# Computing 45 of 81 Gaussian taps and reordering the set-up of a two-stage convolution kernel

### What is the reference?

```python
x = x + _L0_conv_ref(_gn(x), L0_conv_weight, L0_conv_bias)
x = x + _L1_conv_ref(_gn(x), L1_conv_w_in, ...)      # 1x1, FFT filter, 7x7 depthwise, 1x1

# inside _L0_conv_ref
a = c * c * sx2 + s * s * sy2
b = c * s * (sx2 - sy2)
d = s * s * sx2 + c * c * sy2
det = a * d - b * b
ia, ib, id_ = (d / det, -b / det, a / det)
q = ia * (xx * xx) + 2.0 * ib * (xx * yy) + id_ * (yy * yy)   # xx, yy = -4 .. 4
ker = jnp.exp(-0.5 * q)
ker = ker / jnp.sum(ker, axis=(-2, -1), keepdims=True)
out = conv(x, ker, padding 4) + bias
```

### What was edited?

The Gaussians are computed for the first five rows of taps only (45 of 81), and taps of rows 5 to 8 are read from the mirrored row backwards; the sum for the normalisation is twice the first 36 plus the last nine. GpSimd clears the small buffers and `x_hi` first, waits until VectorE has finished six small operations, and then clears `toep`, `x_lo` and `z`. Half of the statistics of image 0 moves ahead of the normalisation. VectorE places every fourth block in place of every second one. The first combination is made before the others, each rounded half and each `taps_lo` follows its combination, and the transforms of the image stand between them.

```diff
@@ -22,6 +22,7 @@
 
 B, C, H, W = 16, 32, 96, 96
 K9, PAD9 = 9, 4
+GTAPS = K9 * (PAD9 + 1)
 C2, PATCH = 64, 8
 K7, PAD7 = 7, 3
...
@@ -257,21 +259,25 @@
         lw = xb[:, 0, 0:1, :].rearrange("p a (o t) -> p (a o) t", t=3)
         small = x1[:, 1, 0:8, :].rearrange("p a w -> p (a w)")[:, 0:18 * C].rearrange("p (k o) -> p k o", o=C)
         grid = xbn[:, 0, :, :].rearrange("p a n -> p (a n)")[:, 0:3 * K9 * K9].rearrange("p (k t) -> p k t", k=3)
-        gtmp = room[:, 0:K9 * K9 * C].rearrange("p (t o) -> p t o", o=C)
+        gtmp = room[:, 0:GTAPS * C].rearrange("p (t o) -> p t o", o=C)
         toep = pix[:, :, :].rearrange("p k n -> p (k n)")[:, 0:4 * K9 * P].rearrange(
             "p (b d m) -> p b d m", b=4, d=K9)
         toep_room = room[:, 0:3 * K9 * P].rearrange("p (b d m) -> p b d m", b=3, d=K9)
         toep_parts = [(toep[:, 1], 2.0 / 3.0), (toep_room[:, 0], 2.0 / 3.0), (toep_room[:, 2], -8.0 / 3.0),
                       (toep_room[:, 1], -8.0 / 3.0), (toep[:, 2], 4.0), (toep[:, 3], 1.0)]
-        gauss = zside[:, :, :, :, :].rearrange("p r a c n -> p (r a c n)")[:, PC * PX:PC * PX + K9 * K9 * C].rearrange("p (t o) -> p t o", o=C)
-        g9 = gauss.rearrange("p (y x) o -> p y x o", y=K9)
+        gauss = zside[:, :, :, :, :].rearrange("p r a c n -> p (r a c n)")[:, PC * PX:PC * PX + GTAPS * C].rearrange("p (t o) -> p t o", o=C)
+        g9 = gauss.rearrange("p (y x) o -> p y x o", y=PAD9 + 1)
         x1_flat = x1[:, :, :, :].rearrange("p i a w -> p i (a w)")
         win_in = yg[:, 0:C2]
         CONSTS = 16 * (2 * R + 5 + 3 * BANDS)
 
         toep_blocks = [(slice(C * yi, C * yi + C), b, yo, R * (b - 1) + yi - yo + PAD9)
                        for yi in range(R) for b in range(NB) for yo in range(R) if 0 <= R * (b - 1) + yi - yo + PAD9 < K9]
-        toep_shares = {"dve": toep_blocks[0::2], "act": toep_blocks[1::2]}
+        toep_shares = {"dve": toep_blocks[0::4], "act": [t for j, t in enumerate(toep_blocks) if j % 4]}
+
+        def tap_row(q, tap):
+
+            return g9[q, tap, :, :] if tap <= PAD9 else g9[q, K9 - 1 - tap, ::-1, :]
 
         @block.sync
...
@@ -300,7 +306,7 @@
             for c in range(2):
                 sp.dma_start(bdw_col[PX * c:PX * c + PX, :],
                              b_dw[c:c + 1, :].broadcast_to([PX, C2 // 2])).then_inc(const_loads, 16)
-            sp.wait_ge(zeroed, 7)
+            sp.wait_ge(zeroed, 2)
             for q in range(BANDS):
                 sp.dma_start(win_in[C * q:C * q + C, :], w_in).then_inc(const_loads, 16)
...
@@ -377,13 +383,14 @@
 
         @block.gpsimd
         def _(pool):
+            pool.memset(win[:, :, :], 0.0).then_inc(zeroed, 1)
+            pool.memset(wout[:, :, :, :], 0.0).then_inc(zeroed, 1)
+            pool.memset(minus_half[:, :], -0.5).then_inc(zeroed, 1)
             pool.memset(x_hi[:, :, :, :].bitcast(F32), 0.0).then_inc(zeroed, 1)
+            pool.wait_ge(setup_dve, 6)
+            pool.memset(toep, 0.0).then_inc(zeroed, 1)
             pool.memset(x_lo[:, :, :, :].bitcast(F32), 0.0).then_inc(zeroed, 1)
             pool.memset(z[:, :, :, :, :], 0.0).then_inc(zeroed, 1)
-            pool.memset(win[:, :, :], 0.0).then_inc(zeroed, 1)
-            pool.memset(wout[:, :, :, :], 0.0).then_inc(zeroed, 1)
-            pool.memset(toep, 0.0).then_inc(zeroed, 1)
-            pool.memset(minus_half[:, :], -0.5).then_inc(zeroed, 1)
 
             def mix_inner(i, s):
...
@@ -533,14 +540,15 @@
             act.wait_ge(zeroed, 7)
             act.wait_ge(gauss_ready, 1)
             for q, b, yo, tap in toep_shares["act"]:
-                nc.scalar.activation(toep[q, (2, 0, 3)[b], :, C * yo:C * yo + C], g9[q, tap, :, :], ACT.Copy).then_inc(toep_copied, 1)
-            for a in range(2):
-                split_high(0, a, True)
-            act.wait_ge(setup_dve, 32)
+                nc.scalar.activation(toep[q, (2, 0, 3)[b], :, C * yo:C * yo + C], tap_row(q, tap), ACT.Copy).then_inc(toep_copied, 1)
             for j, (source, scale) in enumerate(toep_parts):
-                nc.scalar.activation(taps_hi[:, j], source, ACT.Copy, scale=scale).then_inc(setup_act, 1)
-            for a in range(2, AHEAD):
-                split_high(0, a, True)
+                if j < AHEAD - 1:
+                    split_high(0, j, True)
+                act.wait_ge(combined, min(j + 1, 4))
+                if j >= 4:
+                    act.wait_ge(toep_copied, len(toep_blocks))
+                nc.scalar.activation(taps_hi[:, j], source, ACT.Copy, scale=scale).then_inc(rounded, 1)
+            split_high(0, AHEAD - 1, True)
             act.wait_ge(const_loads, CONSTS)
             for q in range(BANDS):
...
@@ -602,10 +623,10 @@
             link(v.tensor_tensor(k(17), k(10), k(14), ALU.mult))
 
 
-            taps = [P, K9 * K9, C]
+            taps = [P, GTAPS, C]
 
             def term(j):
-                return (grid[:, j, :].unsqueeze(2).broadcast_to(taps), k(15 + j).unsqueeze(1).broadcast_to(taps))
+                return (grid[:, j, 0:GTAPS].unsqueeze(2).broadcast_to(taps), k(15 + j).unsqueeze(1).broadcast_to(taps))
 
             link(v.tensor_tensor(gtmp, *term(0), ALU.mult))
             link(v.tensor_tensor(gauss, *term(1), ALU.mult))
@@ -617,15 +638,13 @@
             link(v.tensor_tensor(gtmp, gtmp, gauss, ALU.add))
 
             dve.wait_ge(setup_act, 3)
-            link(v.tensor_reduce(k(0), gauss.rearrange("p t o -> p o t"), AX.X, ALU.add))
-            link(v.reciprocal(k(1), k(0)))
+            stats1(0, 0, range(3))
+            link(v.tensor_reduce(k(0), gauss[:, 0:K9 * PAD9, :].rearrange("p t o -> p o t"), AX.X, ALU.add))
+            link(v.tensor_reduce(k(2), gauss[:, K9 * PAD9:GTAPS, :].rearrange("p t o -> p o t"), AX.X, ALU.add))
+            link(v.scalar_tensor_tensor(k(3), k(0), 2.0, k(2), ALU.mult, ALU.add))
+            link(v.reciprocal(k(1), k(3)))
             v.tensor_tensor(gauss, gauss, k(1).unsqueeze(1).broadcast_to(taps), ALU.mult).then_inc(gauss_ready, 1)
 
-
-            def group_mean(gn, st, counted, n, mean):
-                dve.wait_ge(counted, n)
-                v.memset(gn[:, 8:9], 0.0)
...
@@ -798,8 +809,8 @@
                 v.scalar_tensor_tensor(here, inv_ps[u % 2][:, 0:UQ * PX].rearrange("p (y c) -> p y c", y=PATCH),
                                        bout_col[:, :], here, ALU.add, ALU.add).then_inc(out_ready, 1)
 
+            stats1(0, 0, range(3, 6))
             dve.wait_ge(const_loads, CONSTS)
-            stats1(0, 0, range(6))
             group_var(gn1, 0, 0, gmean1, diff1, var1)
             group_eps(gn1, 0, 0, gvar1, veps1)
...
@@ -810,26 +821,35 @@
 
             dve.wait_ge(gauss_ready, 1)
             for q, b, yo, tap in toep_shares["dve"]:
-                v.tensor_copy(toep[q, (2, 0, 3)[b], :, C * yo:C * yo + C], g9[q, tap, :, :]).then_inc(toep_copied, 1)
+                v.tensor_copy(toep[q, (2, 0, 3)[b], :, C * yo:C * yo + C], tap_row(q, tap)).then_inc(toep_copied, 1)
             dve.wait_ge(toep_copied, len(toep_blocks))
 
             outer, both, mid = toep_room[:, 0], toep_room[:, 1], toep_room[:, 2]
+
+            def low_part(j):
+
+                source, scale = toep_parts[j]
+                dve.wait_ge(rounded, j + 1)
+                v.scalar_tensor_tensor(taps_lo[:, j], source, scale, taps_hi[:, j].bitcast(F32),
+                                       ALU.mult, ALU.subtract).then_inc(taps_ready, 1)
+
             v.tensor_tensor(outer, toep[:, 2], toep[:, 3], ALU.add).then_inc(scratch, 1)
+            dve.wait_ge(scratch, 4)
+            v.tensor_tensor(toep[:, 1], outer, toep[:, 0], ALU.add).then_inc(combined, 1)
+            dve.wait_ge(combined, 1)
+            v.tensor_tensor(outer, outer, toep[:, 0], ALU.subtract).then_inc(combined, 1)
+            low_part(0)
             v.scalar_tensor_tensor(both, toep[:, 3], 0.25, toep[:, 2], ALU.mult, ALU.add).then_inc(scratch, 1)
             dve.wait_ge(scratch, 5)
-            v.tensor_tensor(toep[:, 1], outer, toep[:, 0], ALU.add).then_inc(scratch, 1)
-            dve.wait_ge(scratch, 6)
-            v.tensor_tensor(outer, outer, toep[:, 0], ALU.subtract).then_inc(scratch, 1)
-            v.scalar_tensor_tensor(mid, toep[:, 0], 0.5, both, ALU.mult, ALU.add).then_inc(scratch, 1)
-            dve.wait_ge(scratch, 8)
-            v.scalar_tensor_tensor(both, toep[:, 0], -0.5, both, ALU.mult, ALU.add).then_inc(setup_dve, 1)
-            for j, (source, scale) in enumerate(toep_parts):
-                dve.wait_ge(setup_act, 4 + j)
-                v.scalar_tensor_tensor(taps_lo[:, j], source, scale, taps_hi[:, j].bitcast(F32),
-                                       ALU.mult, ALU.subtract).then_inc(taps_ready, 1)
-
-            for a in range(POOL_PARTS, AHEAD):
-                transform(0, a)
+            v.scalar_tensor_tensor(mid, toep[:, 0], 0.5, both, ALU.mult, ALU.add).then_inc(combined, 1)
+            low_part(1)
+            dve.wait_ge(combined, 3)
```

(26 more changed lines are left out.)

### What does the profiler show before the change?

How to read it: one execution, slowest core, us unless ns; L and a number is a source line. 1 busy time by engine, 2 the same in 40 slices (tenths; PEclk the granted TensorE clock), 3 DMA queues, 4 the chain that set the end, 5 groups by cost and what they waited for, 6 DMA issues and landing times.

```text
span 1812.7 us, 39586 instructions
## 1 busy us (share of the span) xinstructions
PE 1673.6 (92%) x14208; PEld 1449.2 (80%) x14208; DVE 1200.1 (66%) x2833; ACT 847.8 (47%) x1954; POOL 619.4 (34%) x683
## 2 busy tenths in 40 slices
PE   0499999999999999999999999999999999999986
PEld 0498888888888888888889788888978888888855
DVE  8848577584866758476684857668485765848472
ACT  1314536364353635535363544626354462645554
POOL 2334334142432414344242433424243342424130
PEclk9999999999999999999999999999999999999988
DMA  7121233323223332322334232233423333322232
GB/s 134 23 53 44 67 66 80 77 67 72 65 65 69 83 77 68 73 62 64 66 86 80 62 72 59 73 67 80 86 57 71 64 75 66 78 59 59 57 77 62
DMA packets 219803, 125.29 MB, mean 69 GB/s; under 512 B 118744, under 2 KB 217432, under 8 KB 217432
## 3 DMA queue, kind: packets, MB, share of 16 engines
q1 hardware_dynamic: 219608, 122.76, 31.1%
HBM read 23.59 MB, written 18.87 MB: 23 GB/s over the span
## 4 chain that ended last, share of the span: by engine, by line
PE 32%; issue 29%; POOL 18%; DVE 12%; ACT 4%; SPq 2%; DMA 2%; POOLq 1%; DVEq 0%; ACTq 0%
PE conv_ps L870 12%; POOL yg L424 11%; PE inv_ps L893 6%; PE dw_ps L941 4%; POOL x_lo L417 3%; PE two_ps L883 3%; DVE patches L757 3%; DVE st L649 2%; SPq L354 2%; PE two_ps L968 2%; ACT z L487 2%; DMA zside<-z 2%; PE inv_ps L968 1%; PE two_ps L910 1%; POOL xt L408 1%
## 5 line engine op out<-in xcount | busy, mean ns | idle before, releaser
L870 PE MATMUL conv_ps<-x_hi,taps_lo 128*128 128x288 f32 x1728 | 566.2, 328 | 0.0
L870 PE MATMUL conv_ps<-x_hi,taps_hi 128*128 128x288 f32 x1728 | 528.6, 306 | 23.0 <-DVE taps_lo L828 21.1
L870 PE MATMUL conv_ps<-x_lo,taps_hi 128*128 128x288 f32 x1728 | 529.0, 306 | 0.0
L424 POOL TENSOR_TENSOR yg<-yg,fft_col 80x576 f32<-80x576 f32 x256 | 292.6, 1143 | 487.7 <-ACT yg L501 487.7
L739 DVE COPY z<-inv_ps 64x288 f32<-64x288 f32 (+2 forms) x768 | 332.4, 433 | 58.5 <-PE inv_ps L923 38.8
L870 PEld LDWEIGHTS conv_ps<-x_hi,taps_hi 128*128 128x128 f32 x1728 | 327.8, 190 | 45.1 <-DVE taps_lo L828 21.2
L870 PEld LDWEIGHTS conv_ps<-x_lo,taps_hi 128*128 128x128 f32 x1728 | 327.8, 190 | 32.2 <-issue 31.4
L870 PEld LDWEIGHTS conv_ps<-x_hi,taps_lo 128*128 128x128 f32 x1728 | 327.4, 189 | 24.9 <-issue 19.1
L501 ACT ACTIVATE yg<-yg 80x576 f32<-80x576 f32 x256 | 175.2, 684 | 299.8 <-DVE yg L727 299.7
L487 ACT ACTIVATE z<-inv_ps 64x288 f32<-64x288 f32 (+2 forms) x768 | 302.0, 393 | 23.1 <-PE inv_ps L923 4.4
L417 POOL TENSOR_TENSOR x_lo<-xt,x_hi 128x288 fp32r<-128x288 f32 x192 | 153.4, 799 | 375.2 <-ACT x_hi L471 375.2
(11 more groups left out here) (107 smaller groups left out, 1752.7 us busy)
## 6 DMA issues: line engine op xcount, KB each, us to landing
zside<-z SPq DMA_DIRECT2D x768, 78.0 KB, 2.8
x<-in_x_dram SPq DMA_DIRECT2D x64, 288.0 KB, 5.9
xb<-x SPq DMA_DIRECT2D x256, 72.0 KB, 2.1
out_dram<-xb SPq DMA_DIRECT2D x64, 288.0 KB, 4.4
dw<-in_dw_taps_dram SPq DMA_DIRECT2D x4, 1024.0 KB, 15.2
wout<-in_w_out_dram SPq DMA_DIRECT2D x8, 4.0 KB, 2.0
zside<-in_c_grid_dram SPq DMA_DIRECT2D x1, 121.5 KB, 2.1
xb<-in_l_weight_dram SPq DMA_DIRECT2D x4, 12.0 KB, 1.7
```

Of the source, the lines that this page charges most:

```text
L424: pool.tensor_tensor(spectrum[0:NFR, m % YRING], spectrum[0:NFR, m % YRING], fft2_col[0:NFR, GC * m:GC * (m + 1)].unsqueeze(2).broadcast_t ...
L870: done = mm(conv_ps[a % CONV_BANKS][:, 0:CN], taps[:, j, dx, :], data[:, j, :, dx:dx + W], start=(i == 0), stop=(i == MACS - 1))
```

### How fast was the old version?

| what | before |
|---|---|
| time, median of 3 runs | 1812.28 us (1811.53 to 1813.46) |
| time of the profiled execution / its span | 1815.23 us / 1812.7 us |
| TensorE busy / VectorE busy over the span | 92% / 66% |
| granted TensorE clock, 60 to 80 us / 80 to 90 us | 1.00 / 0.83 |
| one small `tensor_scalar` of the head with GpSimd between big memsets (L574) | 0.25 us |
| Exp over 2592 elements (ScalarE) | 2.36 us |
| `gauss_ready` (end of L622) | 42.0 us |
| 18 placing copies on ScalarE, from 42.12 us | 6.48 us |
| end of VectorE's 18 placing copies | 57.4 us |
| one combination of 1152 elements (L817 to L825) | 1.36 us |
| one rounding to `taps_hi` (ScalarE) | 1.16 us |
| last `taps_lo` written | 74.4 us |

### What did the forecast say?

VectorE's chain bounds the head, TensorE mostly the later passes. 15.5 us by placing, 3.4 from copies, little kept of TensorE's extra lead; the first product addition, from 77.11 to 59.3 us, gains 17.8: 1794.5 us, range 1790.5 to 1799.

### Did it help?

New time over old: 0.9908, so faster.

The changed kernel took 1796.28 us (median of four runs, 1794.56 to 1796.61) against 1812.87 us for the kernel before (median of four, 1811.53 to 1814.06). The ratio is 0.9908 with a 95% interval of 0.9892 to 0.9923: 16.6 us less. The profiled execution took 1796.12 us with a span of 1793.9 us. TensorE's busy time over the span hardly changed, 1674.5 us (1673.6 before); VectorE's fell from 1200.1 to 1185.2.

The account below looks back on a forecast made before the run.

Parts of the forecast that it names:

- Memsets behind VectorE's small operations: Head, VectorE: two small operations of 2.48 and 3.66 us fall to 0.25 us with GpSimd's memsets moved, removing about 5.6 us.
- 45 taps in place of 81: Head, VectorE: six passes at about 1.65 us in place of 2.86 save 7.2 us, Exp 1.0, the reduction 1.7.
- Nine copies in place of eighteen: Placing on VectorE: nine copies in place of eighteen, which took 6.91 us, save 3.4 us more; placing ends near 38.5 us.
- The early start of TensorE is not kept beyond VectorE's own gain: First matmul near 44 us, a gain of 24; little of the extra five or six kept, as TensorE awaits VectorE's first addition.
- From the end of placing to the first addition: VectorE: six low halves and three transforms, waiting for ScalarE's splits and roundings, precede the first addition; their end put at 59.3 us.

### Why was the prediction right?

The forecast was 1794.5 us with a range of 1790.5 to 1799, and 1796.28 us was measured. The main cause of the gain: VectorE gets through its set-up work 15.6 us earlier. It reaches its first addition of a convolution product at 61.5 us in place of 77.1, and TensorE, which has two result banks, can't go beyond its second part without it. Right behind that addition VectorE makes the statistics of image 1, at 68.2 us in place of 83.8, and TensorE waits for them last. The forecast named only the first of these two waits; as both stand in a row on VectorE and moved alike, its sum is not changed by it, and no run separates them. Everything behind that point moved with it, by 15.3 us at the end of the first chunk and 16.1 us near the end of the last image. Over eight kernels (before, changed and six variants) this first addition lay between 60.7 and 77.1 us, and the time less its start between 1734.3 and 1736.2 us. The end differs by 16.6 us in the medians; the 1.0 us beyond 15.6 is within the spread of the runs.

Point by point:

- *Memsets behind VectorE's small operations, forecast 5.6 us.* Right: 2.48 and 3.66 us became 0.18 each (the forecast took 0.25), and the start of the next stage moved by 5.9 us. With the old order of memsets put back alone, the first addition came 5.9 us later and the kernel took 1801.8 us, 5.5 more (4.0 when each is set against the kernel before in its own group of runs).
- *45 taps in place of 81, forecast 9.9 us (7.2 for six passes, 1.0 for Exp, 1.7 for the sum).* Right: 2.86 us became 1.66 six times, Exp 2.36 became 1.40, and the reductions with their extra operation take 2.9 us in place of 4.5, about 9.7 us in all. With 81 taps put back alone the first addition came 9.6 us later and the kernel took 1807.3 us, 11.0 more (9.5 set against the kernel before in its own group). Together the two parts make the 15.5 us by which placing starts earlier (50.4 to 34.9 us), as forecast.
- *Nine copies in place of eighteen, forecast 3.4 us.* 3.96 us in place of 6.91: 2.9 us. With straight reads the nine took 3.67 us, so 0.3 us of the missing 0.5 come with the mirrored reads: one of them, beside an operation of GpSimd, took 0.93 us where the same copy read straight took 0.43.
- *The early start of TensorE is not kept beyond VectorE's own gain.* Right, and it is the step that mattered: the first matmul came 21.7 us earlier, the gain is 16.6 us. Holding TensorE back by 8.4 us, with nothing else touched, gave 1795.7 us, no longer than without.
- *From the end of placing to the first addition, forecast 20.8 us (38.5 to 59.3).* This term was mis-sized. It took 22.6 us (38.9 to 61.5), against 19.8 before. The forecast put the 59.3 us without a sum behind it, and it names no work of GpSimd beside VectorE's combinations. In the kernel before, each combination took 1.36 us with GpSimd idle. Now GpSimd's transform of the image falls there: three combinations took 1.80 to 1.83 us and the first low half 1.94 us, 2.0 us more in all. Keeping two of GpSimd's operations away brought the second and third combination and the low half back to 1.36 us, though most of the time won was lost again to the same crowding 10 us later. VectorE's two waits of 1.57 us for ScalarE's rounding in the new order were named in the forecast, without a size. The first addition thus came 2.2 us later than forecast and the time 1.8 us.
- *So the third part of the change (placing shares and new order) pays nearly nothing.* The forecast left it 2.3 us (3.4 from the copies, 1.1 given back). With it undone alone, TensorE started 6.8 us later and the time was 1796.9 us against 1796.3, no difference that these runs resolve, and the first addition came 0.7 us later. The old order with the new shares gave 1796.0 us, with the first addition 0.9 us earlier.

Not settled: whether the first addition moved by a few tenths moves the end by as much. The kernels whose first addition lay between 60.7 and 62.2 us all took 1795.7 to 1796.9 us, in no order. In the profiled executions the old order with the new shares was 1.1 us ahead of the changed kernel at the end of the first chunk (82.6 us against 83.7) and 0.7 us behind it near the end (1694.6 against 1693.9), so that leads of this size are not kept reliably. Nor is it settled what it is worth to hold TensorE back: the last product of the first chunk came 1.8 us earlier (81.9 us), but the median is only 0.6 us lower.

### What carries over to other kernels?

Find the operations of the set-up that the busy engine waits for last (here the addition that frees a result bank and the statistics right behind it), and price the head up to them, on the engine that does them; an earlier start of the busy engine is worth nothing if it then runs into that wait, and the pause can cost it its clock afterwards (here 6.00 us in place of 4.47 for 32 matmuls). When work on one engine is shortened, look at what the other engines will now be doing beside the work that follows: durations read from a quiet stretch do not hold in a crowded one. Clearing buffers is not free merely because it is done on an idle engine.

### What did the runs show of the hardware?

- VectorE's `tensor_scalar` on 32 elements, 0.18 us by itself, took 2.54 and 3.65 us when it met a running memset of GpSimd, and ended with it: at 7.22 and 11.70 us, the memsets at 7.19 and 11.68. This does not hold for every operation with one input: a reciprocal under a memset (10.36 us) took 0.35 us, as it did without one. A two-input operation (7.83 us, 0.19 us long) under the next memset was not slowed, nor were the passes of 1440 elements at 1.66 us under the last memset.
- Two-input operations on both engines slow each other: VectorE's combinations 1.36 to 1.83 us, GpSimd's 0.79 to 1.79 and 1.90 us. The Trainium skill, page GPSIMD Engine Reference, section "Key points", says that GpSimd shares its SBUF interfaces with VectorE, with contention for VectorE's instructions in a two-port mode or with two inputs in SBUF. For the two-input ones these traces agree only in part: they were slowed beside GpSimd's reading operations (1.83 us) and not beside its memsets (0.19 and 1.66 us, as without), and here the measurement decides.
- VectorE's copies of 32 x 288 elements that read nine rows backwards took 0.30 us with GpSimd idle, and up to 0.93 us beside it; the same copies read straight took 0.43 to 0.45 us, beside GpSimd or not.
- TensorE stood idle for 7.0 us in the changed kernel, and its granted clock from 60 to 70 us was 0.50, which is the lower level, 1.2 GHz; one matmul then started every 0.24 us in place of about 0.14. With TensorE held back it had no such gap (its longest wait there was 1.8 us), and the clock there was 1.00. The slow stretch cost nothing up to 68.5 us, where TensorE waited for VectorE anyway. Behind that the next 32 matmuls took 6.00 us in place of 4.47. The kernel before paid nearly the same, 5.94 us, behind its own wait of 2.8 us (clock 0.83 from 80 to 90 us), which is why the comparison of the two does not show it.
